# Reading both operands of a layer's outer products from SBUF, without a copy of one in PSUM

**Profile.** The page is one execution under the profiler, slowest core; times in us unless marked ns, Lnnn a source line. Parts: engine busy times, 40 slices in busy tenths (PEclk is TensorE's granted clock), DMA queues, the critical chain, the costliest instruction groups (busy, mean ns, idle before and its releaser), DMA issues.

```text
span 645.0 us, 6277 instructions
## 1 busy us (share of the span) xinstructions
PE 602.3 (93%) x1990; PEld 366.7 (57%) x1990; DVE 543.7 (84%) x526; ACT 329.0 (51%) x382; POOL 493.4 (76%) x307
## 2 busy tenths in 40 slices
PE   0277999999999999999999999999999999999998
PEld 0034556665665666565666666566656666666453
DVE  2336998989899898989899898989898998999540
ACT  4132646455546546555555556555565465465213
POOL 6765889898988888898979888898979875656220
PEclk9978999999999999999999999999999999999899
DMA  7489998989987585877767685877776776802000
GB/s 232 130 234 273 229 245 197 244 210 272 244 270 208 178 226 175 218 238 203 212 207 192 201 222 165 229 206 204 236 213 185 205 207 190 257 0 71 0 1 0
DMA packets 59881, 122.97 MB, mean 191 GB/s; under 512 B 40024, under 2 KB 43096, under 8 KB 47597
## 3 DMA queue, kind: packets, MB, share of 16 engines
q1 hardware_dynamic: 53748, 117.67, 65.6%
q0 software_dynamic: 5120, 1.29, 1.8%
q10 hardware_dynamic: 980, 3.63, 1.6%
HBM read 120.58 MB, written 1.97 MB: 190 GB/s over the span
## 4 chain that ended last, share of the span: by engine, by line
PE 26%; POOL 26%; issue 19%; ACT 9%; SPq 8%; DVE 6%; DMA 5%; ACTq 0%; POOLq 0%
PE acc L691 23%; POOL z_lo L322 15%; POOL looked_up L311 11%; DMA pair_x<-x_scratch 4%; ACT z_hi L509 4%; ACT hidden L487 4%; DVE whole L609 3%; SPq L398 3%; SPq L362 2%; DVE z L609 2%; SPq L370 2%; DVE zp L609 1%; PE zp L773 1%; ACT direct L487 1%; PE acc L719 1%
## 5 line engine op out<-in xcount | busy, mean ns | idle before, releaser
L322 POOL TENSOR_TENSOR z_lo<-z,z_hi 128x1024 fp32r<-128x1024 f32 x142 | 339.8, 2395 | 92.4 <-ACT z_hi L509 89.6
L691 PE MATMUL acc<-whole,w_whole 128*128 128x512 f32 (+1 forms) x542 | 253.5, 602 | 0.0
L509 ACT ACTIVATE z_hi<-z 128x1024 fp32r<-128x1024 f32 x142 | 150.4, 1059 | 189.1 <-DVE z L609 149.9
L609 DVE TENSOR_TENSOR whole<-field_x,hidden 128x1024 f32<-128x1024 f32 x144 | 162.7, 1146 | 48.1 <-ACT hidden L487 41.9
L311 POOL DMA_INDIRECT looked_up<-in_table,rows_all x160 | 152.8, 955 | 31.3 <-issue 27.3
L691 PE MATMUL acc<-z_hi,w_hi 128*128 128x512 f32 (+1 forms) x442 | 171.6, 469 | 0.1
L691 PEld LDWEIGHTS acc<-whole,w_whole 128*128 128x128 f32 (+1 forms) x542 | 102.0, 191 | 105.9 <-issue 98.9
L691 PE MATMUL acc<-z_lo,w_hi 128*128 128x512 f32 (+1 forms) x442 | 141.1, 401 | 8.7 <-DVE z_lo L618 5.0
L691 PE MATMUL acc<-z_hi,w_lo 128*128 128x512 f32 (+1 forms) x442 | 138.4, 394 | 0.0
L609 DVE TENSOR_TENSOR z<-field_x,hidden 128x1024 f32<-128x1024 f32 x112 | 134.9, 1204 | 0.0
L691 PEld LDWEIGHTS acc<-z_hi,w_hi 128*128 128x128 f32 (+1 forms) x442 | 84.4, 191 | 51.5 <-issue 34.8
(11 more groups left out here) (46 smaller groups left out, 150.2 us busy)
## 6 DMA issues: line engine op xcount, KB each, us to landing
field_x<-x_scratch SPq DMA_DIRECT2D x80, 512.0 KB, 6.5
field_x<-x_scratch SPq DMA_DIRECT2D x160, 256.0 KB, 7.1
pair_x<-x_scratch SPq DMA_DIRECT2D x15, 1170.0 KB
pair_x<-x_scratch SPq DMA_DIRECT2D x17, 468.0 KB
pair_x<-x_scratch SPq DMA_DIRECT2D x16, 234.0 KB
field_x<-in_w ACTq DMA_DIRECT2D x2, 1280.0 KB, 9.4
looked_up<-in_table,rows_all POOLq DMA_INDIRECT x160, 5.8
x_scratch<-looked_up SPq DMA_DIRECT2D x32, 40.0 KB
```

The lines of the kernel that those rows point to most:

```text
L322: nc.gpsimd.tensor_tensor(z_lo[at, LO.slot(s.c, unit), 0:unit.n], z[at, Z.slot(s.c, unit), 0:unit.n], z_hi[at, HI.slot(s.c, unit), 0:unit. ...
L509: nc.scalar.activation(z_hi[at, slot, 0:unit.n], src, ACT.Copy).then_inc(hi_ready, 1)
L609: nc.vector.tensor_tensor(dst, x, h, ALU.mult).then_inc(ready, 1)
L691: done = nc.tensor.matmul(dst, w[at, k], v[at, k], start=start and k == 0, stop=stop and k == unit.n - 1)
```

**Old kernel.**

| | before |
|---|---|
| median of 3 runs | 646.42 us |
| the profiled execution's own time / its span | 646.77 / 645.0 us |
| TensorE busy, granted clock | 602.3 us (93%), 0.987 |
| DVE busy | 543.7 us (84%) |
| ACT busy | 329.0 us (51%) |
| POOL busy | 493.4 us (76%) |
| HBM traffic | 190 GB/s over the span |

**Reference program.**

```python
e = jnp.stack([tbl_0[ids[:, 0]], ..., tbl_38[ids[:, 38]]], axis=1)      # (512, 39, 16)
def _cin(x, Ws, bs):
    F0 = x.shape[1]
    h = x
    outs = []
    for i, (W, b) in enumerate(zip(Ws, bs)):
        L = W.shape[-1]
        Fk = h.shape[1]
        Wr = W.reshape(F0, Fk, L)
        z = jnp.einsum('bfd,bgd->bfgd', x, h)
        cur = jax.nn.relu(jnp.einsum('bfgd,fgl->bld', z, Wr) + b[None, :, None])
        if i != n - 1:
            h = cur[:, :L // 2]
            direct = cur[:, L // 2:]
        else:
            direct = cur
        outs.append(direct)
    return jnp.concatenate(outs, axis=1).sum(-1)
h = jnp.concatenate([cin, dense_ctx], axis=1)
h = jnp.maximum(h @ W_top1 + b_top1, 0.0)
h = jnp.maximum(h @ W_top2 + b_top2, 0.0)
y = h @ W_top3
```

**Modification.** Layer 0's products read `h` from `pair_x[:, TILES0]` in SBUF, where it lies anyway. ACT's copy of that tile to PSUM, its semaphore and the waits on it are gone; DVE waits for the tile's load instead. The PSUM bank stays allocated under another name, for the dense tower. The order and number of all other instructions is as it was.

```diff
-        x_psum = pb("x_psum", [P, COLS])
+        second_spare = pb("second_spare", [P, COLS])
...
             sp.wait_ge(x_stored[1], STORE_INC)
-            sp.wait_ge(x_in_psum, 1)
             sp.wait_ge(*layer0_made(0))
...
-            def x_to_psum(c):
-                act.wait_ge(x_f_loaded, (c + 1) * PAIR_X_INC)
-                if c > 0:
-                    act.wait_ge(*layer0_made(c - 1))
-                nc.scalar.activation(x_psum[0:ROWS0], pair_x[:, TILES0], ACT.Copy).then_inc(x_in_psum, 1)
...
                     high_part(s, unit)
-                    if i == X_TO_PSUM and s.more:
-                        x_to_psum(s.c + 1)
...
                 if unit.layer == 0:
-                    x, h = pair_x[:, tiles], x_psum[0:ROWS0]
+                    x, h = pair_x[:, tiles], pair_x[:, TILES0]
...
                     if unit.first and unit.layer == 0:
-                        dve.wait_ge(x_in_psum, s.c + 2)
+                        dve.wait_ge(x_f_loaded, (s.c + 2) * PAIR_X_INC)
...
-            dve.wait_ge(x_in_psum, 1)
+            dve.wait_ge(x_f_loaded, PAIR_X_INC)
...
-                h = x_psum[0:ROWS0].unsqueeze(1).to_broadcast([ROWS0, unit.n, COLS])
+                h = pair_x[:, TILES0].unsqueeze(1).to_broadcast([ROWS0, unit.n, COLS])
                 nc.vector.tensor_tensor(first_z[:, tiles], pair_x[:, tiles], h, ALU.mult).then_inc(first_z_ready, 1)
```

More of the change, by code:

```diff
@@ L93 @@
 GATHERS_AFTER = (1, 1, 1, 1, 1, 2, 1, 1, 1)
-X_TO_PSUM = 8
 STORE_BEHIND = 2
@@ L233, in build @@
         zp = pb("zp", [P, ZP_SLOTS, UNIT, COLS])
-        top1_acc = [acc[LAST.u][:], hidden1[:], x_psum[:], spare[:]]
+        top1_acc = [acc[LAST.u][:], hidden1[:], second_spare[:], spare[:]]
         top2_acc = [zp[:, 0, 0], zp[:, 0, 1]]
@@ L269, in build @@
         split_used = sem("split_used")
-        x_in_psum = sem("x_in_psum")
         hidden_ready = [sem("hidden1_ready"), sem("hidden2_ready")]
@@ L539, in finish_layer2 @@
                 relu(direct2[:], acc_of(2, s)[:], cin_b_sb[:, 2:3]).then_inc(drained[2], 1)
-            x_to_psum(0)
             act.wait_ge(first_z_used, 1)
```

**Predicted.** TensorE was taken to bound the steady part narrowly. DVE's loss of 3.6 us less 2.6 us reserve, plus POOL's 0.5 us, gave 1.5 us in each of 15 steps, 22 us: 668 us, between 648 and 688 us.

**Outcome.** The kernel now needs 9.4% more time.

| | before | after |
|---|---|---|
| median | 646.46 us (4 runs, 645.12 to 648.53) | 707.77 us (4 runs, 703.24 to 709.95) |
| ratio, 95% interval | | 1.0943 [1.0909, 1.0977] |
| the profiled execution's own time / its span | 646.77 / 645.0 us | 703.24 / 701.4 us |

What follows compares the result with a forecast made beforehand.

Steps and rivals of the forecast that it cites:

- What bounds the kernel: Steady part: TensorE bounds it narrowly, DVE's products run little ahead, and POOL's subtractions arrive when needed, twice a step.
- about 2.6 us of reserve a step: DVE's wait for ACT's `hidden`, 41.9 us in all, about 2.6 us a step, taken off DVE's loss.
- A product alone costs the same: DVE's products: 896 elements from SBUF alone took 1.09 us, 1024 with PSUM 1.20 us, so no added cost.
- the removed copy brings nothing: ACT's copy to PSUM: ACT is half idle, so removing the copy gains no time.
- The two engines meet, and one blocks the other: Layer 0's four products and POOL's 2.4 us subtractions both read SBUF twice; the later one waits for the earlier to end.
- The gather of 1.22 us: The one place such a DVE operation met POOL: a gather took 1.22 us instead of 0.94, a hint of blocking.
- Who loses how much: Layer 0 in each step: DVE loses 2.4 to 4.8 us, 3.6 in the middle; 1.0 is left after its reserve.
- a second meeting with a later subtraction: Later in the same step, a product of DVE meets POOL's subtraction of 316.25 again.
- only 0.5 us: POOL's own delay in a step, about 0.5 us, added to the loss because TensorE already waits for POOL.
- Its 0.6 us: POOL's subtraction at 312.69 waits 0.6 us for DVE's product begun at 312.11.
- 1.5 us in each of 15 steps: The whole loss: DVE's 1.0 us beyond its reserve plus POOL's 0.5 us a step, 22 us in all.
- its upper case of about 685 us: Kernel time if DVE lost the full 4.8 us a step: about 685 us.

**Why the prediction was right about the direction and wrong about the size.**

**The main cause.** The kernel takes 707.77 us instead of 646.46 because POOL's subtraction `z_lo = z - z_hi`, which reads SBUF twice, cannot read while DVE's four layer-0 products, which now read SBUF twice as well, follow each other in the middle steps. It takes 5.7 us instead of 2.4, TensorE waits 3.3 us longer for it, and in most steps then works at the lower clock and loses 1.7 us more: 4.97 us in a step of 35.84 us. With the copy and all waits kept and only the operand read from SBUF the kernel took 709.87 us, so nothing else of the change matters.

**What bounds the kernel: right.** The prediction said that TensorE bounds the time narrowly, that POOL's subtractions arrive when they are needed, and that DVE has about 2.6 us of reserve a step. TensorE's waits for POOL (weight loads and matmuls) went from 15.2 and 1.8 us to 56.9 and 42.4 us; the two kinds of rows overlap and are not to be added.

**A product alone costs the same; the removed copy brings nothing: right.** In the middle steps after, the products with both operands in SBUF took 1.20 us, as with one in PSUM; the kernel with the copy kept took 709.87 us, the one without it 707.77 us, with ranges that overlap.

**The two engines meet, and one blocks the other: right.** In the middle steps a subtraction took 5.72 us instead of 2.41, and with the first and third product from SBUF a product took 2.28 us instead of 1.20. The Trainium skill, "SBUF — State Buffer" (Who interferes with whom; Summary: rules for kernel authors), says that a DVE instruction with two SBUF inputs contends with a GpSimd instruction that reads SBUF, and that the second to issue is blocked until the first finishes. The traces agree that one is blocked, but not on the order: the subtraction issued at 338.37 was also held up by products issued after it, at 338.93, 340.07 and 341.20, and in an early step with only the operand changed a product that was issued while a gather of POOL ran also waited for a subtraction issued 0.53 us after it (4.03 us).

The prediction called the gather of 1.22 us in the first microseconds the one place where such a DVE operation met POOL. There was a second, and it spoke against a long wait. In the kernel before, DVE's six short operations `w_lo`, both of whose operands lie in SBUF, ran without a gap beside gathers that took 1.00 and 1.02 us instead of 0.94:

```profile
14.40 2.10 DVE L581 TENSOR_TENSOR w_lo<-field_x,w_hi 128x256 fp32r<-128x256 f32 x6 [2.15 <-ACT w_whole L483]
14.64 1.00 POOL L311 DMA_INDIRECT looked_up<-in_table,rows_all  x1 [0.30 <-issue]
```

**Who loses how much: the step that failed.** For a middle step the prediction had "the subtraction at 312.69 waits 0.6 us for the product begun at 312.11, the next product waits up to 2.4 us for it", and a second meeting with a later subtraction. It took the port to change hands after each instruction, charged DVE with 2.4 to 4.8 us a step, and set DVE's reserve of 2.6 us against it; for POOL it put only 0.5 us. But the products follow each other without a gap, each starting some 0.07 us before the record of the one before it ends, and DVE kept the port (the way into SBUF that the two share) through all four. In the middle steps DVE lost nothing and POOL 3.3 us, for which there is no reserve; the second meeting did not take place, as the later subtraction began at 345.22, after the last product had ended at 341.87. Its 0.6 us were right only for a run of one: with the first product alone from SBUF the subtraction took 2.89 us, steps were mostly 36.30 us and the kernel 658.57 us. With the first and third from SBUF and a PSUM product between, the port did change hands, the third product took 2.28 us, DVE's reserve hid it, and the kernel took 660.2 us. The prediction's picture is that kernel, not the one with four in a row: with one, two, three and four in a row POOL's subtraction took 2.89, 4.01, 5.09 and 5.72 us.

**The clock: left out.** Behind the wait the granted clock was 0.59 over 4 us, where it had been 1.00, and eight matmul records took 5.29 us instead of 3.59. The Trainium skill, "TensorE: Matmul & The Clock Gate" (Part 1: The HAM clock gate), says that the clock has two levels, 2.4 GHz when busy and 1.2 GHz when idle; the rows agree that it fell after TensorE had idled. With three unused matmuls put into the wait of the kernel after, the records took 3.60 us in all but one middle step, and the kernel 699.7 us instead of 707.77. In three steps of the kernel with only the operand changed, the same wait of 3.4 us left the clock at 1.00, and those steps were 1.70 us shorter; so the fall is likely but not certain in each step.

**The sum.** The prediction had 1.5 us in each of 15 steps, 22 us. The middle steps have 4.97 us, and the profiled executions differ by 703.24 - 646.77 = 56.5 us: between the first and the last of the 15 starts of layer 0 the distance grew from 501.7 to 561.2 us, 59.5 us, and outside of it some 3 us were gained. Even its upper case of about 685 us (by its own terms, 4.8 less 2.6 plus 0.5 us in 15 steps, it is about 687 us) lay below the measured time.

**What to carry to other kernels.**

Where DVE and POOL work side by side, keep one operand of DVE's two-operand instructions in PSUM; here a copy of 0.60 us on a half idle engine saved 5 us a step. If it must be SBUF twice, ask how long the unbroken run of such instructions is that the other engine can meet: in the middle steps here the delay was what was left of the run, not of one instruction (2.89 us for a run of one, 5.72 us for a run of four), and an instruction on PSUM in between lets the other engine in. Charge the wait to the engine that loses, with that engine's own reserve, and where TensorE comes to idle because of it, add the lower clock behind the wait.

**What the runs showed of the hardware that was not expected.**

- DVE's products with two SBUF operands held POOL's subtraction off through a run of two, three or four (records of 4.0, 5.1 and 5.7 us instead of 2.4), and the port passed to POOL as soon as one with a PSUM operand stood in between (2.9 us). All of them read `pair_x` twice; no run tried another tensor.
- The issue of an indirect gather on POOL is held up too: 5.28 us instead of 0.96 beside four products, 2.43 us beside one. In the kernel before, a gather of 1.22 us in the first microseconds, issued during a DVE operation on SBUF alone, is likely the same effect; the six short operations in a row that are shown above lengthened a gather by less than 0.1 us.
- Once POOL had the port, DVE waited for the whole subtraction. The timeline of the kernel after, near the end, where no gathers are left between the subtractions, has a product of 0.67 us that took 2.85 us:

```profile
582.63 2.21 DVE L595 TENSOR_TENSOR z<-pair_x 117x1024 f32<-117x1024 f32 x1
...
586.08 6.08 POOL L320 TENSOR_TENSOR z_lo<-z,z_hi 117x1024 fp32r<-117x1024 f32 x2 [2.32 <-PE acc L677]
587.04 2.85 DVE L595 TENSOR_TENSOR whole<-pair_x 117x512 f32<-117x512 f32 x1
```

There (the POOL record holds two subtractions) the port went to POOL between the third and the fourth product although these followed without a gap. So an unbroken run does not hold the port in every case.

- POOL can keep the port over two instructions as well. In the second step of five of the kernels tried (with only the operand changed; with the first, the first two, the first three, and the first and third product from SBUF) the first product, issued while a gather ran, waited also for the subtraction behind it and took 4.0 us. What decides between two that wait was not isolated.
